# Hyperbolic attention in a four-engine pipeline: splits beside u, a later turn, two roots for heads 1 and 2

## The chip, the cores and the metric

The kernel runs on one core of a Trainium2 chip. The metric is the device time of one execution in microseconds (us). Engines are TensorE (PE in the profile; PEld its weight loads), VectorE (DVE), ScalarE (ACT), GpSimd (POOL) and the sync engine (SP), which only issues DMAs.

## What is computed

Two transformer layers on x of 8 x 512 rows of 128, each attention and feed-forward with a layer norm after. The change is in layer 0's attention, whose 16 heads are 8 wide and whose scores are hyperbolic distances:

```
q = project(q) * sigmoid(radial)         # project: x * tanh(c|x|) / (c|x|)
dist2 = |q|^2 + |k|^2 - 2 q.k
denom = max((1 - |q|^2) * (1 - |k|^2), EPS)
dist = arccosh(1 + 2 * dist2 / denom)
attn = softmax(-dist / sqrt(8));  out = attn @ project(v)
```

For each batch that is 16 x 512 x 512 distances. With u = dist2/denom, arccosh(1 + 2u) is either ln(1 + 2(u + sqrt(u^2 + u))) or 2 ln(sqrt(u) + sqrt(u + 1)).

## The kernel before

Queries are handled in 32 tiles. A tile is four heads of one batch against all its 512 x 512 pairs, so a batch is four tiles, g = 0 to 3, and `body` (one for each engine) runs once a tile. For each head j of the four, U[j], V[j], W[j] are 128 x 2048 in SBUF. The steps of a tile n:

- `head_r` (L1329, VectorE): r = 1/(1-|q|^2) * 1/(1-|k|^2) into U, four pieces of 128 x 512. Its first factor is a 1 MB broadcast load (`load_rq`, L366, SP queue) that waits for r of head 3 of the tile before, since it overwrites the same buffer.
- `head_u` (L1348, VectorE): U = max(scores, 0) * U; scores come from TensorE into PSUM (`scores`, L442).
- `head_v` (L1357, VectorE), for heads not in TWO_ROOTS: V = (U + 1) * U.
- `head_root` (L780, L782, L785, ScalarE): for a head in TWO_ROOTS two roots, V = sqrt(U) and U = sqrt(U + 1); else one, V = sqrt(V).
- `add` (L1069, GpSimd's DMA queue): V += U, 1 MB, by an accumulating DMA. r(j) of the next tile waits for it, as does the logarithm.
- `head_log` (L801) and a body later `head_exp` (L807), ScalarE, into W.
- `weigh` (L454, TensorE): products of W with V's rows; ScalarE's logarithm of the next tile overwrites W and waits for it.

I write r(0), u(1), add(0) for a step of one head. VectorE's body i makes r, u and v of tile i + 1, ScalarE's roots and logarithms of tile i and exponentials of tile i - 1, TensorE's scores of tile i + 1 and products of tile i - 1. Beside these run, for earlier rows, output projection, layer norm (`stats_a`, `layernorm_attention`, L1397, L1399), the turn of y1 (L484), its copy y_t (L1405), the feed-forward (L491, L498, L1409) and the second norm (`layernorm_ffn`, L1417); and, for the next batch, the norms of q and k (`norm_newton`, g = 0), their projection to the ball (`project_to_ball`, g = 1), and |q|^2, |k|^2 with the reciprocals (`ball_norms`, g = 2).

For the scores q and k are split in three bf16 parts each: `split_highs` (L1030, L1032), `split_middles` (L1038), `split_lows` (L1045 to L1050; a = 0 and a = 1 are q's and k's halves of the rows) and `split_scalars` (L1058 to L1064), all on GpSimd for the next batch. 1/(1-|q|^2) is turned by TensorE (`turn_rq`, L432), copied by ScalarE (`keep_rq`, L795), stored and loaded by SP (L359, L366). `turn_pair` (L347) transposes the rows by DMA for the scores.

The order on each engine is the order in which its `body` is written; semaphores alone tie engines together.

Of the kernel before, what the change touches and what calls it, by code (L numbers as in the profile page):

```python
# [45 lines left out]
QT = SEQ // P  # L46
# [6 lines left out]
TINY = 1e-18  # L53
TWO_ROOTS = (0, 1)
GATES_AT = (0, 0, 2)
# [7 lines left out]
def emit(nc, x, w_qkvb, b_qkv, w_o, b_o, b_b, curvature, radial, w_gate, w_up, w_down,  # L63
         w_qkv1, b_qkv1, b_q1, w_o1, b_o1, pos_emb, w1, w2, h1, h2, w3, ffn_scales, s3, out):
    with ExitStack() as ctx:
# [349 lines left out]
        def _(pe):  # L415
# [130 lines left out]
            def body(pe, i, has, g, pre, proj):  # L546
# [6 lines left out]
                if has(-6):  # L553
                    turn_y1(i - 6)
                    ffn_up(i - 6, evacuated)
                    ffn_gate(i - 6)
                if g == 2 and pre:
                    turn_rq((i - g) // QT + 1, i - 1 if has(-2) else 0)
                if has(-1):
# [3 lines left out]
                if has(-1):  # L563
                    weigh(i - 1, 1)
                if g == 3 and proj:
                    turn_x(i + 7, gated)
# [202 lines left out]
        def _(act):  # L769
# [83 lines left out]
            def body(act, i, has, g, pre, proj):  # L853
                for j in range(GH):
                    if has(0):
                        head_root(i, j)
                    if j == 3 and has(-7):
                        variance_root(i - 7, *NORM_B)
                    if j == 3 and has(-6):
                        variance_root(i - 6, *NORM_A)  # L860
                    if j == 3 and g == 0 and pre:
                        norm_root((i - g) // QT + 1)
# [7 lines left out]
                if has(-6):  # L870
                    silu(i - 6)
                if g == 2 and pre:
                    keep_rq((i - g) // QT + 1)
                for j in range(GH):
                    if has(0):
                        head_log(i, j)

            def last_root(count):
# [124 lines left out]
        def _(pool):  # L1003
# [100 lines left out]
            def body(pool, i, has, g, pre, proj):  # L1104
                b = (i - g) // QT + 1
                late = g == 2 and pre
                if late:
                    need(pool, "u_done", 8 * i + 8, alone=True)
                    split_highs(b, i - 3 if has(-4) else None)
                if has(0):  # L1110
                    add(i, 0)
                if late:
                    split_middles(b)
                if g > 1 and proj:
                    square_y(i + 6, g - 2)
                if g == 0 and has(-1) and has(7):
                    square_y(i + 7, 3)
                if late:
                    split_lows(b, 0, True)
                if has(0):  # L1120
                    add(i, 1)
                if late:
                    split_lows(b, 1, True)
                if g > 0 and proj:
                    residual(i + 7)
                if has(0):
                    add(i, 2)
                    add(i, 3)
                if g == 2 and pre:
                    split_scalars(b)  # L1130
                if has(0):
                    gather_v(i, g)
                if g == 3 and proj:
                    square_y(i + 7, 2)
                    residual(i + 8)
# [68 lines left out]
        def _(dve):  # L1204
# [284 lines left out]
            def body(dve, i, has, g, pre, proj):  # L1489
# [7 lines left out]
                if has(-7):  # L1497
                    layernorm_ffn(i - 7)
                if has(-6):
                    layernorm_attention(i - 6)  # L1500
                if has(1):
                    front(0)
                if has(-6):
# [15 lines left out]
                if has(1):  # L1519
                    front(2)  # L1520
                    head_u(i + 1, 2)
                if g == 3 and proj:
                    copy_x_turned(i + 7)
# [15 lines left out]
                if g == 3 and proj:  # L1539
                    copy_x_turned(last)  # L1540
                if has(1):
                    head_v(i + 1, 2)
                if g == 3 and proj:
# [295 lines left out]
```

## Time and profile before

| what | us |
|---|---|
| median of 3 runs | 1728.14 (1726.93 to 1731.4) |
| profiled execution, device time | 1724.19 |
| span of its profile | 1722.4 |
| VectorE busy | 1333.5 (77%) |
| ScalarE busy | 1150.8 (67%) |
| TensorE busy | 1088.1 (63%) |
| GpSimd busy | 485.5 (28%) |
| adds v += u, 128 issues, median to landing | 9.6 |
| row loads, 32 issues, median to landing | 5.4 |

The median is 4.0 above the profiled execution. Layer 0's pipeline takes about the first 1,170 us; then come its last tiles and layer 1. Busy shares are means over stages with different limits, so rows are read below from the pipeline alone. Of a row of the timeline the first number is the start from the span's beginning, the second the duration; the brackets tell how long the engine stood idle ahead of it and what ended that.

### The profile page before, as it was taken

How to read it: one execution, taken by the hardware profiler on the slowest of the kernel's cores; microseconds unless marked ns; L12 is line 12 of the kernel's file. 1: busy time of each engine (PE TensorE's matmuls, PEld its weight loads, DVE VectorE, ACT ScalarE, POOL GpSimd, SP SyncE). 2: the span in 40 equal slices, each digit the busy share in tenths (PEclk: the TensorE clock that was granted, in tenths of full speed). 3: DMA queues.
4: the chain of work that ended last, by engine and by line, in shares of the span. 5: the costliest groups of instructions: out<-in, count | busy, mean ns of one | idle time of the engine just before them, and what ended most of it. 6: DMA issues, size and time to landing. Idle time of an engine off the chain costs nothing. (4 is left out here: it accounts for less than half of the span.)

```text
span 1722.4 us, 12901 instructions
## 1 busy us (share of the span) xinstructions
PE 1088.1 (63%) x3638; PEld 474.3 (28%) x3638; DVE 1333.5 (77%) x2234; ACT 1150.8 (67%) x876; POOL 485.5 (28%) x460
## 2 busy tenths in 40 slices
PE   2254455665765676566566565566407988979897
PEld 1010111222222222222222222223204454454544
DVE  5887688899899889888888978753584968969721
ACT  1497997997999799799799799994103333333331
POOL 3114314214114212421411401110362452624400
PEclk8566676666766676667666676676757989999999
DMA  1776996897788888798688778871000000000000
GB/s 41 173 168 148 183 187 137 185 182 164 153 176 163 168 174 167 152 193 169 137 183 182 157 154 177 181 155 65 0 0 0 1 0 13 0 1 13 0 13 13
DMA packets 107077, 194.96 MB, mean 113 GB/s; under 512 B 74080, under 2 KB 85088, under 8 KB 86496
## 3 DMA queue, kind: packets, MB, share of 16 engines
q0 software_dynamic: 18432, 134.23, 38.2%
q1 hardware_dynamic: 88544, 59.55, 15.5%
q8 instruction: 43, 0.70, 0.2%
q14 instruction: 58, 0.48, 0.1%
HBM read 40.39 MB, written 2.36 MB: 25 GB/s over the span
## 5 line engine op out<-in xcount | busy, mean ns | idle before, releaser
L1348 DVE SCALAR_TENSOR_TENSOR u<-scores,u 128x1024 f32<-128x1024 f32 x256 | 301.3, 1219 | 77.5 <-PE scores L442 75.0
L454 PE MATMUL bc_pv<-w,v_group 128*9 128x512 f32 x1024 | 263.1, 663 | 46.3 <-ACT w L807 46.3
L1329 DVE TENSOR_SCALAR u<-recip_q_bc,recip_k 128x512 f32<-128x512 f32 x512 | 238.7, 529 | 35.9 <-DMA v<-u 30.3
L807 ACT ACTIVATE w<-w,curvature_sb 128x2048 f32<-128x2048 f32 x128 | 245.8, 1990 | 0.4
L442 PE MATMUL scores<-op_qk 64*128 64x512 bf16 x512 | 182.8, 476 | 96.1 <-DVE u L1348 86.2
L801 ACT ACTIVATE w<-v 128x2048 f32<-128x2048 f32 x128 | 234.2, 1898 | 0.7 <-DMA v<-u 0.3
L676 PE MATMUL scores<-u,qk_rows 128*128 128x512 f32 x512 | 221.5, 595 | 0.0
L1069 POOL DMA_DIRECT2D v<-u x128 | 114.9, 941 | 278.6 <-ACT u L782 213.0
L1357 DVE SCALAR_TENSOR_TENSOR v<-u 128x2048 f32<-128x2048 f32 x64 | 161.7, 2530 | 0.0
L785 ACT ACTIVATE v<-v 128x2048 f32<-128x2048 f32 x64 | 120.3, 1901 | 38.9 <-DVE v L1357 38.9
L676 PEld LDWEIGHTS scores<-u,qk_rows 128*128 128x128 f32 x512 | 98.0, 192 | 124.2 <-issue 122.7
L780 ACT ACTIVATE v<-u 128x2048 f32<-128x2048 f32 x64 | 121.8, 1903 | 10.7 <-DVE u L1348 10.3
L782 ACT ACTIVATE u<-u 128x2048 f32<-128x2048 f32 x64 | 122.3, 1911 | 2.1
L1076 POOL COPY v_group<-v_hat 128x144 f32<-128x144 f32 x32 | 11.1, 347 | 384.2 <-PE bc_pv L454 384.2
L454 PEld LDWEIGHTS bc_pv<-w,v_group 128*9 128x9 f32 x1024 | 47.1, 97 | 227.4 <-issue 174.3
L442 PEld LDWEIGHTS scores<-op_qk 64*128 64x128 bf16 x512 | 39.9, 103 | 232.3 <-issue 180.3
L325 POOL TENSOR_TENSOR recip_q_bc<-w 128x1024 f32<-128x1024 f32 x20 | 76.4, 3858 | 37.8 <-issue 37.8
L491 PE MATMUL wide<-y_t,w_up_sb 128*128 128x128 f32 x168 | 46.2, 448 | 61.3 <-DVE y_t L1405 61.3
L801 ACT ACT_TABLE_LOAD x32 | 41.1, 1283 | 59.8 <-PE bc_pv L454 59.4
L319 POOL TENSOR_TENSOR recip_q_bc<-w 128x1024 f32<-128x1024 f32 x20 | 50.5, 2538 | 92.8 <-DVE w L1615 59.0
L484 PE MATMUL small<-ident_f,y 128*128 128x128 f32 x28 | 13.3, 477 | 98.3 <-DVE y L1399 98.3
L930 ACT ACTIVATE u<-scores,qk_rows 128x512 f32<-128x512 f32 x32 | 22.0, 687 | 77.7 <-PE scores L676 77.6
(268 smaller groups left out, 1911.6 us busy)
## 6 DMA issues: line engine op xcount, KB each, us to landing
v<-u POOLq DMA_DIRECT2D x128, 1024.0 KB, 9.6
recip_q_bc<-recip_q_rows SPq DMA_DIRECT2D x32, 1024.0 KB, 5.4
op_qk<-qk_rows SPq DMA_TRANSPOSE x128, 4.8
qk_rows<-in_h SPq DMA_DIRECT2D x2, 1024.0 KB
out_x<-x_res SPq DMA_DIRECT2D x8, 256.0 KB, 2.2
x_in<-in_x SPq DMA_DIRECT2D x24, 64.0 KB, 3.5
qk_rows<-in_w SPq DMA_DIRECT2D x3, 256.0 KB
u<-in_x SPq DMA_DIRECT2D x8, 64.0 KB, 2.1
```

The source lines that it names most:

```text
L442: ins = nc.tensor.matmul(SC[half][:, c, :], OP[64 * e:64 * e + 64, p, 1, kt * P:(kt + 1) * P], OP[64 * e:64 * e + 64, p, 0, :], start=True ...
L454: ins = nc.tensor.matmul(BCPV[32 * j:32 * j + HD + 1, :], VG[:, kt, j, :], W[:, j, kt * SEQ:(kt + 1) * SEQ], start=(kt == 0), stop=(kt == ...
L676: ins = nc.tensor.matmul(FB[m], w[:, k, m * P:(m + 1) * P], src[:, half, k, :], start=(k == 0), stop=(k == 3))
L780: nc.scalar.activation(V[:, j, :], U[:, j, :], ACT.Sqrt).then_inc(S["first_root"], 1)
L782: nc.scalar.activation(U[:, j, :], U[:, j, :], ACT.Sqrt, bias=1.0).then_inc(S["roots_done"], 1)
L785: nc.scalar.activation(V[:, j, :], V[:, j, :], ACT.Sqrt).then_inc(S["roots_done"], 1)
L801: nc.scalar.activation(W[:, j, :], V[:, j, :], ACT.Ln, bias=0.0 if j in TWO_ROOTS else 1.0, scale=1.0 if j in TWO_ROOTS else 2.0).then_inc ...
L807: nc.scalar.activation(W[:, j, :], W[:, j, :], ACT.Exp, scale=NEGS2 if j in TWO_ROOTS else NEGS).then_inc(S["e_done"], 1)
L1069: nc.gpsimd.dma_start(V[:, j, :], U[:, j, :], accum_op=ALU.add).then_inc(S[f"added_{j}"], 16)
L1329: ins = nc.vector.tensor_scalar(U[:, j, kt * SEQ:(kt + 1) * SEQ], RAS[:, j, :], rb, 1.0 / EPS, ALU.mult, ALU.min)
L1348: nc.vector.scalar_tensor_tensor(u, SC[half][:].rearrange("p a b -> p (a b)"), 0.0, u, ALU.max, ALU.mult).then_inc(S["u_done"], 1)
L1357: nc.vector.scalar_tensor_tensor(V[:, j, :], U[:, j, :], 1.0, U[:, j, :], ALU.add, ALU.mult).then_inc(S["v_done"], 1)
```

## The change

TWO_ROOTS goes from heads 0, 1 to heads 1, 2. So v is now made for heads 0 and 3: v(0) right behind u(2), v(3) where it was. TensorE's `turn_rq` moves from ahead of both `weigh` behind the second, ScalarE's `keep_rq` from ahead of the logarithms between the second and the third. The splits leave the body g = 2, where they stood among the adds, for g = 1 and g = 2, each behind a wait for a certain r. VectorE's r(0) moves between the two layer norms, and ScalarE's root for the second norm ahead of the root of head 3.

```
-TWO_ROOTS = (0, 1)
+TWO_ROOTS = (1, 2)
...
-                if g == 2 and pre:
-                    turn_rq((i - g) // QT + 1, i - 1 if has(-2) else 0)
                 if has(-1):
                     weigh(i - 1, 0)
                 if has(1):
                     scores(i + 1, 1)
                 if has(-1):
                     weigh(i - 1, 1)
+                if g == 2 and pre:
+                    turn_rq((i - g) // QT + 1, i - 1 if has(-2) else 0)
...
                 for j in range(GH):
+                    if j == 3 and has(-7):
+                        variance_root(i - 7, *NORM_B)
                     if has(0):
                         head_root(i, j)
-                    if j == 3 and has(-7):
-                        variance_root(i - 7, *NORM_B)
...
-                if g == 2 and pre:
-                    keep_rq((i - g) // QT + 1)
                 for j in range(GH):
                     if has(0):
                         head_log(i, j)
+                    if j == 2 and g == 2 and pre:
+                        keep_rq((i - g) // QT + 1)
...
-                late = g == 2 and pre
-                if late:
-                    need(pool, "u_done", 8 * i + 8, alone=True)
-                    split_highs(b, i - 3 if has(-4) else None)
...
                     add(i, 2)
                     add(i, 3)
+                if g == 1 and pre:
+                    need(pool, "r_done", 4 * i + 6, alone=True)
+                    split_highs(b, i - 2 if has(-4) else None)
+                    need(pool, "r_done", 4 * i + 7, alone=True)
+                    split_middles(b)
                 if g == 2 and pre:
+                    need(pool, "r_done", 4 * i + 5, alone=True)
+                    split_lows(b, 1, True)
                     split_scalars(b)
                 if has(0):
                     gather_v(i, g)
+                if g == 1 and pre:
+                    need(pool, "r_done", 4 * i + 8, alone=True)
+                    split_lows(b, 0, True)
...
                     layernorm_ffn(i - 7)
+                if has(1):
+                    front(0)
                 if has(-6):
                     layernorm_attention(i - 6)
-                if has(1):
-                    front(0)
...
                     head_u(i + 1, 2)
+                    head_v(i + 1, 0)
...
-                if has(1):
-                    head_v(i + 1, 2)
```

GpSimd, the body g = 2 of the first batch, before: from the wait for u(3) to the wait for the reciprocals.

```order
L1030 CAST qk_rows<-y_hat 128x128x8
L1032 TENSOR_TENSOR y_hat<-y_hat,qk_rows 128x1024
L1069 DMA v<-u 128x2048
L1038 CAST qk_rows<-y_hat 128x128x8
L1018 TENSOR_TENSOR y_sq<-layer_turns 128x384
L1045 TENSOR_TENSOR qk_rows<-y_hat,qk_rows 128x64x8
L1048 COPY qk_rows<-qk_rows 128x64x8 x2
L1050 COPY qk_rows<-qk_rows 128x64x8
L1069 DMA v<-u 128x2048
```

The same engine, from the end of the body g = 1 on, after:

```order
L1030 CAST qk_rows<-y_hat 128x128x8
L1032 TENSOR_TENSOR y_hat<-y_hat,qk_rows 128x1024
L1038 CAST qk_rows<-y_hat 128x128x8
L1076 COPY v_group<-v_hat 128x144
L1045 TENSOR_TENSOR qk_rows<-y_hat,qk_rows 128x64x8
L1048 COPY qk_rows<-qk_rows 128x64x8 x2
L1050 COPY qk_rows<-qk_rows 128x64x8
L1069 DMA v<-u 128x2048
L1018 TENSOR_TENSOR y_sq<-layer_turns 128x384
```

Highs and middles now stand ahead of the gather of v, and one half of the lows ahead of the next tile's add(0); between the adds only squares and residual are left.

TensorE, a body g = 2: the turn (L432), products with V (L454), scores (L442) and the turn of the outputs (L463). Before:

```order
L498 MATMUL small<-y_t,w_gate_sb 128x128 x3
L432 MATMUL turn<-ident_f,recip_q 64x128
L454 MATMUL bc_pv<-w,v_group 9x512 x8
L442 MATMUL scores<-op_qk 128x512 x4
L454 MATMUL bc_pv<-w,v_group 9x512 x8
L442 MATMUL scores<-op_qk 128x512 x8
```

After:

```order
L498 MATMUL small<-y_t,w_gate_sb 128x128 x3
L454 MATMUL bc_pv<-w,v_group 9x512 x8
L442 MATMUL scores<-op_qk 128x512 x4
L454 MATMUL bc_pv<-w,v_group 9x512 x8
L432 MATMUL turn<-ident_f,recip_q 64x128
L442 MATMUL scores<-op_qk 128x512 x8
```

The turn passed both groups of products and the scores of head 1.

VectorE, an early body with g = 1: u(2) and r(3) in the first piece, the copies behind u(3) and the bias of x's projection in the second.

```order
 L1331 UNCONDITIONAL_BRANCH
 L1348 SCALAR_TENSOR_TENSOR u<-scores,u 128x1024 x2
+L1357 SCALAR_TENSOR_TENSOR v<-u 128x2048
 L1363 COPY o_t<-bc_pv 128x512
 L1329 TENSOR_SCALAR u<-recip_q_bc,recip_k 128x512 x4
@@ -239,5 +241,4 @@
 L1231 COPY x_t<-wide 128x128
 L1369 COPY o<-turn 128x4x36
-L1357 SCALAR_TENSOR_TENSOR v<-u 128x2048
 L1236 TENSOR_TENSOR layer_turns<-wide,b_qkv_sb 128x24x16
```

v of one head now stands between u(2) and r(3), and one of the two behind u(3) is gone.

## Rows read from the trace of the kernel before

**Rows 1.** Windows between r(0) of four tiles: stretch, length, busy of engines (instructions), TensorE's granted clock, DMA share, GB/s

```profile
629.71:660.98 31.27, 20.27 (x74) 8.30 (x74) 27.96 (x52) 31.04 (x22) 4.33 (x7) 0.66 0.84 169
660.98:695.95 34.97, 22.20 (x77) 8.86 (x77) 33.71 (x58) 31.34 (x22) 11.94 (x12) 0.65 0.81 160
695.95:735.73 39.78, 23.54 (x78) 9.20 (x78) 34.32 (x59) 30.55 (x21) 14.66 (x22) 0.63 0.75 158
735.73:769.68 33.95, 23.59 (x80) 9.55 (x80) 29.16 (x56) 30.76 (x22) 5.90 (x9) 0.70 0.87 186
```

**Rows 2.** Windows, one stretch of five batches, tiles 7 to 26

```profile
276.81:980.35 703.54, 441.51 (x1541) 176.78 (x1541) 627.83 (x1091) 619.10 (x417) 185.89 (x229) 0.66 0.81 167
```

**Rows 3.** Timeline of VectorE in the body g = 2: start, us, what

```profile
695.95 5.25 DVE L1329 TENSOR_SCALAR u<-recip_q_bc,recip_k 128x512 f32<-128x512 f32 x4
...
712.96 2.36 DVE L1348 SCALAR_TENSOR_TENSOR u<-scores,u 128x1024 f32<-128x1024 f32 x2 [4.23 <-PE scores L442]
```

**Rows 4.** By line, 200 to 1120 us: r, v, u; ns min/median/max of one

```profile
L1329 DVE TENSOR_SCALAR u<-recip_q_bc,recip_k x424: 416/481/3967, 210.8 to 1119.9; 128x512 f32<-128x512 f32 x142
L1357 DVE SCALAR_TENSOR_TENSOR v<-u x54: 2276/2292/3359, 201.0 to 1108.5; 128x2048 f32<-128x2048 f32 x54
L1348 DVE SCALAR_TENSOR_TENSOR u<-scores,u x210: 1207/1217/1225, 215.1 to 1117.1; 128x1024 f32<-128x1024 f32 x105
```

**Rows 5.** Timelines of TensorE and ScalarE in the body g = 2

```profile
706.35 0.42 PE L432 MATMUL turn<-ident_f,recip_q 128*64 128x128 f32 x1 [1.97 <-DVE recip_q L1314]
712.42 1.28 ACT L801 ACT_TABLE_LOAD   x1 [5.35 <-PE bc_pv L454]
```

**Rows 6.** By line, one DMA issue each: time of issue, then us to landing

```profile
L366 SPq DMA_DIRECT2D recip_q_bc<-recip_q_rows x1: 326/326/326, 649.0 to 649.0; - x1
DMA to landing us min/median/max: 5.6/5.6/5.6
L1069 POOL DMA_DIRECT2D v<-u x1: 857/857/857, 652.9 to 652.9; - x1
DMA to landing us min/median/max: 7.5/7.5/7.5
L347 SPq DMA_TRANSPOSE op_qk<-qk_rows x1: 2009/2009/2009, 670.7 to 670.7; - x1
DMA to landing us min/median/max: 6.7/6.7/6.7
L347 SPq DMA_TRANSPOSE op_qk<-qk_rows x1: 1202/1202/1202, 713.4 to 713.4; - x1
DMA to landing us min/median/max: 2.3/2.3/2.3
L366 SPq DMA_DIRECT2D recip_q_bc<-recip_q_rows x1: 342/342/342, 66.3 to 66.3; - x1
DMA to landing us min/median/max: 10.3/10.3/10.3
```

**Rows 7.** Windows: behind a row load's issue, behind an add's issue, the projection

```profile
649.00:649.90 0.90, 0.90 (x6) 0.86 (x5) 0.90 (x1) 0.90 (x1) 0.00 (x0) 0.50 0.00 0
687.57:689.00 1.43, 0.00 (x0) 0.00 (x0) 1.43 (x1) 0.17 (x1) 1.43 (x2) 0.50 0.08 21
665.02:670.30 5.28, 5.28 (x24) 1.50 (x23) 5.14 (x9) 5.00 (x5) 0.00 (x0) 0.87 1.00 208
```

**Rows 8.** Timeline of VectorE in the body g = 3

```profile
737.31 0.29 DVE L1405 COPY y_t<-small 128x128 f32<-128x128 f32 x1
...
745.24 2.36 DVE L1348 SCALAR_TENSOR_TENSOR u<-scores,u 128x1024 f32<-128x1024 f32 x2 [3.08 <-PE scores L442]
...
753.38 1.67 DVE L1329 TENSOR_SCALAR u<-recip_q_bc,recip_k 128x512 f32<-128x512 f32 x4
```

**Rows 9.** Timelines of ScalarE and GpSimd: a root that waited for v, its add

```profile
732.78 1.91 ACT L785 ACTIVATE v<-v 128x2048 f32<-128x2048 f32 x1 [1.00 <-DVE v L1357]
734.99 0.91 POOL L1069 DMA_DIRECT2D v<-u  x1 [1.11 <-ACT v L785]
```

More of the change, by code:

```diff
@@ L1105, in body @@
                 b = (i - g) // QT + 1
-                late = g == 2 and pre
-                if late:
-                    need(pool, "u_done", 8 * i + 8, alone=True)
-                    split_highs(b, i - 3 if has(-4) else None)
                 if has(0):
                     add(i, 0)
-                if late:
-                    split_middles(b)
                 if g > 1 and proj:
@@ L1117, in body @@
                     square_y(i + 7, 3)
-                if late:
-                    split_lows(b, 0, True)
                 if has(0):
                     add(i, 1)
-                if late:
-                    split_lows(b, 1, True)
                 if g > 0 and proj:
```

## The prediction

> **What bounds the kernel now.** I read the windows first. The first 1,170 us are a software pipeline over 32 query tiles. Nothing in the change touches the last 550 us, so the question is the time of a tile. I cut the trace where VectorE starts r of head 0. [rows 1] has four such stretches, bodies g = 0, 1, 2, 3 of one batch: 31.27, 34.97, 39.78 and 33.95 us, together 139.97, and ScalarE is busy about 31 us in each. The four alike lie in 703.54 us for five batches [rows 2]. So g = 2 is the dear body, and ScalarE alone would allow about 31.
>
> The timeline of VectorE comes next. In g = 2, r(0) takes 5.25 us where it takes 1.67 elsewhere, and u(1) waits 4.23 us for its scores [rows 3]. The reader should see two causes. First, the splits of q and k run on GpSimd just then, and r(0) is an operation from SBUF to SBUF: one piece of r stretches from 481 ns up to 3967 ns and v from 2292 up to 3359, while u, whose first operand is in PSUM, stays between 1207 and 1225 [rows 4]. Second, TensorE stands still 1.97 us ahead of the turn of 1/(1-|q|^2), and behind it in its queue are the products with V and the scores that u(1) wants; ScalarE, whose logarithms wait for those products, then stands 5.35 us [rows 5].
>
> **Splits and turn.** In g = 2 the change takes 3.58 us (5.25 - 1.67) off r(0) and, with the turn behind the products, most of the 4.23. The splits themselves are not fewer. Highs follow r(1), middles r(2), lows of k r(3), lows of q the next r(0). The work beside them is 2.3 us of u and in g = 1 another 1.1 of SiLU read from PSUM, against 3.2, 2.2, 2.9 and 2.9 us of splits (estimates from the spans of these GpSimd operations, which the old order shows stretched or not). What sticks out may hit r(2), v(0) and y1; I charge 0.3 us in g = 1 and 0.4 in g = 2. Lows of k now stand ahead of the next add(0) on GpSimd's queue, and delay its issue by about 3 us, but that add has to wait for the row load anyway (below).
>
> **Two roots for heads 1 and 2.** Root instructions stay six a tile. But v(0) of 2.20 us now stands on VectorE between u(2) and r(3), where v(2) stood after r(3) and u(3). VectorE does no more work, yet what follows r(3) comes 2.2 us later. That is the load of 1/(1-|q|^2) rows for the next tile: the sync queue issues it as r(3) ends. The adds v += u wait behind it. [rows 6] shows this: row load issued at 649.0, add(0) at 652.9, landed 7.5 us later, at 660.4, so 11.4 us from the issue of the load. And r(0) of the next tile waits for add(0), as U is its source. At present the sum is below what VectorE and ScalarE need; with 2.2 us more it is not.
>
> **r(0) between the norms.** Where VectorE stood 0.67 to 1.56 us for a root, r(0) covers it, but y1 then comes after r(0), and its turn, which r(0) hid, lies open: about 0.6 us. Between the two I count nothing gained on VectorE; y1 is later by up to 1 us if r(0) has to wait.
>
> **The loop that I expect to set the time.** From r(0) to u(1): r(0) 1.6, the norm to y1 0.55, turn of y1 0.48 and its semaphores 0.07, so y_t at 2.7 us. From y_t to u(1) it is 745.24 - 737.31 = 7.93 us (up, gate, products of heads 0 and 1, scores) [rows 8]. Sum 10.6. In g = 1 VectorE's own work is longer: 2.7 + 0.2 + u(0) 2.27 + the projection 5.28 (the stretch from 665.02 to 670.30) + r(1) 1.7 = 12.15 [rows 7]. From u(1) to r(3) it is 8.14 now (753.38 - 745.24), 7.95 without the copy of x that only g = 3 has [rows 8]; plus v(0) 2.20, plus r(3) 1.67 and 0.07 to the issue: 11.9, 12.1 in g = 3. From the issue of the row load to add(0) landed 11.4 as above, if both transposes that follow the load also go ahead of the add. The second is issued 1.6 us after the load, and add(0) now comes at the same time as the load: v(0) to the end of its root and the add's issue is 2.2 us (732.78 to 734.99 for another head) [rows 9], and v(0) to the end of r(3) also 2.2. So the add may slip in ahead of the transposes: 10.2 at the low end, the load's 1.0 and 3.6 and the add's 5.1 and 0.4. I take the middle, 10.8.
>
> That gives 33.3 (g = 0), 12.15 + 0.3 + 11.9 + 10.8 = 35.1 (g = 1), 33.7 (g = 2), 33.5 (g = 3): **135.6 us a batch**. Against 139.97 the body g = 2 gains 6.1, g = 0 loses 2.0 and the others move by half a microsecond. Five batches at 135.6 are 678, so **25.5 us** less than 703.54. At 10.2 and 11.4 it would be 37.5 and 13.5.
>
> Ends of the pipeline. At the start v(0) of tile 0 comes only after all four u, so the first add is issued some 12 us later; r(0) of tile 1, which now waits for a row load, starts about 3 us late, and tile 2 some 5. The bodies without a feed-forward part then have no y_t chain and run at ScalarE's 31 to 33 us, two of them shorter than now by 5 and 3, and the first g = 2 by 7: by tile 7 about 8 us ahead. Tile 27's body gains 2.5; tiles 28 to 30, without splits, lose 2.3 together, and the last v(0) 0.7. Sum: 25.5 + 8 + 2.5 - 2.3 - 0.7 = **33 us**. From the profiled execution's 1724.2 this is 1691; its median run is 1728.14, so 1695.
>
> **A rule weighed.** The transpose issued at 670.7 with adds in flight took 6.7 us to land and the one issued at 713.4, with none, 2.3; the row load issued at 66.3, also into adds, took 10.3 against 5.6 [rows 6]. So a newcomer on the other queue can be held up by what is in progress. The Trainium skill, DMA: Bandwidth & Descriptors, section on queues, rings and completion order, says that each DMA engine takes turns between its queues packet by packet. The transpose speaks against that rule here; the load of 10.3 us, about twice its usual time, speaks for it.
>
> **Rivals.**
> 1. The two queues share the engines at once. Then the load (3.6 us of data) and add(0) (5.1, an estimate: 7.5 less 1.45 to its first data, 0.4 to its semaphore and 0.5 of waiting) are both through 8.7 us after the load's first data, which is 1.0 after its issue: 10.1 with the 0.4 to its semaphore, at the low end of my term. With the transposes' data fully behind the add, and nothing of GpSimd's splits felt, four bodies make 132.1, and the kernel 1672 to 1676. That is the rule's result.
> 2. The loop through DMA does not close, since r(0) gets its add in time, and ScalarE is the bound. Its 31 us a body plus 0.4 for the products, and VectorE's 33 us in g = 1, give 127 a batch: 1650. For it: the DMA engines are busy only 75 to 87% [rows 1]. Against it: the order of load and adds is fixed by r(3) and root(0), and both depend on v(0).
> 3. **Slower:** add(0) overtakes the row load. The load's first data come 3.2 to 3.4 us after v(0) (2.2 + 0.07 + 0.96), the add's 3.7 (2.2 + 1.45, the engines of the DMA stand still from 649.00 to 649.90 behind the issue of a load, and all but still from 687.57 to 689.00 behind that of an add [rows 7]; the last tenth is an estimate). If the add is first, the load waits for it, as at 66.3, and then alternates with add(1): landed some 12.5 us after the add's start, so 16.6 after v(0) against 13.1. That is 3.5 us in each body but g = 1, where lows of k hold the add back: 18 bodies, 63 us, 1758. It decides from 0.3 to 0.5 us: a slightly later r(3), behind a late copy of the head sums, is enough. The break-even with before is about 1.4 us in each of 24 bodies.
> 4. No gain beyond g = 2's stretched r: the other bodies lose what the waits give (v(0) stretched by the gather, y1 late by lows of q, 11.4 as the term): 138.5 a batch, 1715 to 1726.
>
> **How the numbers follow.** Forecast 0.52 (1682 to 1708), rival 1 0.15, rival 2 0.08, rival 3 0.09, rival 4 0.16, a third of it inside 0.3%, which is about what a measurement of this kernel can tell from no change (5 us), and a little of it slower. So faster 0.82, same 0.07, slower 0.11. The likeliest gives 1695 us. To hold 8 in 10 the range takes in the forecast, rival 1 and most of rival 4: 1668 to 1722. Rivals 2 and 3 are left out.
>
> **What would show each step.** In the changed profile: every piece of r near 481 ns and no 4 us one (splits); no wait of TensorE ahead of the turn, and ScalarE's 5.35 gone (turn); VectorE idle ahead of r(0), ended by the DMA v<-u, some 0.5 to 3 us in most bodies (the loop); stretches near 33.3, 35.1, 33.7, 33.5; an idle 0.6 us ahead of the copy of y_t; issue of the row load to landing still 5 to 6 us (rival 3: 10 and more). I am wrong if r(0) never waits for a DMA, or if a body g = 0 is still at 31 us; and on the wrong side if row loads land late.

## The result and the profile after

| kernel | median, us | ratio to before |
|---|---|---|
| before, same chip and calls | 1727.5 (1724.68 to 1731.4) | |
| changed | 1822.5 (1810.35 to 1830.69) | 1.054 [1.048, 1.061] |

The changed kernel is 95 us slower, outside the range on record and on the other side. The profiled span is 1828.9 us against 1722.4. Tile 7's r(0) starts at 293.45 (before 276.81), so 16.6 us were lost by then. The windows between r(0) of tiles 17 to 21, and the five batches of [rows 2], show most of the rest (columns as in [rows 1]):

```profile
690.52:725.22 34.70, 20.35 (x74) 8.31 (x74) 28.20 (x52) 34.02 (x26) 6.89 (x7) 0.65 0.82 161
725.22:761.88 36.66, 22.73 (x77) 8.96 (x77) 32.62 (x57) 30.03 (x21) 13.09 (x14) 0.64 0.81 169
761.88:797.49 35.61, 22.63 (x78) 9.05 (x78) 31.75 (x58) 30.48 (x22) 8.45 (x14) 0.64 0.85 154
797.49:850.16 52.67, 24.81 (x80) 9.48 (x80) 29.74 (x54) 29.05 (x18) 7.13 (x10) 0.63 0.94 121
293.45:1072.15 778.70, 448.84 (x1542) 179.72 (x1542) 609.37 (x1091) 619.37 (x417) 173.21 (x223) 0.64 0.84 151
```

In this batch g = 2 fell from 39.78 to 35.61, but g = 3 rose from 33.95 to 52.67: the times of its DMA packets add up to a larger share (0.94), and they move less (121 GB/s against 186). Over five batches 75.2 us were added. The bodies g = 0, 1, 2, 3 take 35.7, 36.0, 39.7 and 44.4 us in the mean of tiles 7 to 26; before, 31.8, 35.5, 39.5 and 33.8.

Two parts did what they are for. By line, 200 to 1120 us, a piece of r takes at most 1284 ns where it took 3967 [rows 4]; and in the body g = 2 TensorE's turn waits for nothing, though ScalarE's table load still waits for the products, 3.61 us instead of 5.35 [rows 5]:

```profile
L1329 DVE TENSOR_SCALAR u<-recip_q_bc,recip_k x376: 417/479/1284, 211.6 to 1114.2; 128x512 f32<-128x512 f32 x188
```

```profile
777.19 0.30 PE L432 MATMUL turn<-ident_f,recip_q 128*64 128x128 f32 x1
...
772.85 1.28 ACT L801 ACT_TABLE_LOAD   x1 [3.61 <-PE bc_pv L454]
```

The loss shows in the groups of the page. VectorE's r, ScalarE's logarithm and TensorE's turn of y1 wait, and GpSimd's residual, which never waited before:

```profile
L1329 DVE TENSOR_SCALAR u<-recip_q_bc,recip_k 128x512 f32<-128x512 f32 x512 | 220.3, 492 | 187.9 <-DMA v<-u 186.0
L801 ACT ACTIVATE w<-v 128x2048 f32<-128x2048 f32 x128 | 236.6, 1901 | 72.7 <-DMA v<-u 68.5
L484 PE MATMUL small<-ident_f,y 128*128 128x128 f32 x28 | 13.3, 475 | 199.6 <-DVE y L1399 199.6
L1012 POOL TENSOR_TENSOR x_res<-x_in,b_ob_sb 128x128 f32<-128x128 f32 x24 | 26.8, 1118 | 123.8 <-DMA x_in<-in_x 123.8
```

Before, r waited 30.3 us for the adds, the logarithm 0.3, the turn of y1 98.3. Now follow one place, the end of the body g = 2. The sync queue issues row load, two transposes and the x load; GpSimd issues add(0) and add(1). By line, each issue and its landing, and each engine's wait:

```profile
L366 SPq DMA_DIRECT2D recip_q_bc<-recip_q_rows x1: 335/335/335, 785.3 to 785.3; - x1
DMA to landing us min/median/max: 6.1/6.1/6.1
L1069 POOL DMA_DIRECT2D v<-u x1: 875/875/875, 785.3 to 785.3; - x1
DMA to landing us min/median/max: 12.1/12.1/12.1
L347 SPq DMA_TRANSPOSE op_qk<-qk_rows x1: 1199/1199/1199, 785.7 to 785.7; - x1
DMA to landing us min/median/max: 28.3/28.3/28.3
L347 SPq DMA_TRANSPOSE op_qk<-qk_rows x1: 1319/1319/1319, 787.2 to 787.2; - x1
DMA to landing us min/median/max: 33.0/33.0/33.0
L354 SPq DMA_DIRECT2D x_in<-in_x x1: 887/887/887, 788.7 to 788.7; - x1
DMA to landing us min/median/max: 32.0/32.0/32.0
L1069 POOL DMA_DIRECT2D v<-u x1: 857/857/857, 791.6 to 791.6; - x1
DMA to landing us min/median/max: 28.7/28.7/28.7
```

Against [rows 6], where add(0) came 3.9 us behind the load, both are now issued at 785.3. The load is hardly touched (6.1 against 5.6) and the add waits for it (12.1 against 7.5). But the two transposes behind the load, which took 5.7 and 5.0 us before, take 28.3 and 33.0. The timelines of GpSimd and VectorE show who pays:

```profile
785.27 0.88 POOL L1069 DMA_DIRECT2D v<-u  x1 [7.50 <-ACT v L785]
...
791.58 0.86 POOL L1069 DMA_DIRECT2D v<-u  x1
820.74 0.45 POOL L1012 TENSOR_TENSOR x_res<-x_in,b_ob_sb 128x128 f32<-128x128 f32 x1 [28.30 <-DMA x_in<-in_x]
821.14 1.80 POOL L1069 DMA_DIRECT2D v<-u  x2
```

```profile
797.49 1.68 DVE L1329 TENSOR_SCALAR u<-recip_q_bc,recip_k 128x512 f32<-128x512 f32 x4 [1.87 <-DMA v<-u]
...
820.36 2.14 DVE L1329 TENSOR_SCALAR u<-recip_q_bc,recip_k 128x512 f32<-128x512 f32 x4 [17.62 <-DMA v<-u]
```

The x load is issued behind the transposes on their queue, the residual waits for it, and the residual stands ahead of add(2) and add(3) on GpSimd: they are issued 35.9 us after add(0). r(1) meanwhile stands 17.62 us for add(1), which no residual held back: it was issued at 791.6 and itself took 28.7 us. The DMA view of that stretch, 797.49 to 820.36 (queue: packets, MB, share of 16 engines' time):

```profile
DMA  9256799992129499459279719988991933922996
...
DMA packets 1509, 1.33 MB, mean 58 GB/s; under 512 B 1263, under 2 KB 1391, under 8 KB 1391
...
q1 hardware_dynamic: 1375, 0.36, 77.5%
q0 software_dynamic: 133, 0.96, 37.2%
```

The kernel before, 655 to 672.9, with adds alone. Its two transposes were through by then: of the sync queue 1130 packets went from 652.9 to 655 and 8 from there to 672.9.

```profile
DMA packets 516, 3.78 MB, mean 211 GB/s; under 512 B 56, under 2 KB 56, under 8 KB 56
...
q0 software_dynamic: 506, 3.75, 102.0%
```

A packet of the adds' queue (q0) took 0.58 us in the mean before (1.02 x 16 x 17.9 / 506) and 1.02 now (0.372 x 16 x 22.87 / 133). The times of packets overlap, so that the shares add up to over 100%, and the first line, busy tenths in 40 slices of the stretch, goes down to 1: the engines are not occupied all the time, but they carry about a quarter.

A body g = 0 of the same kernel looks different. Here load and add(0) also meet (issued at 713.34 and 713.32), and both transposes take 26.7 us. From 720 to 738:

```profile
DMA packets 990, 3.80 MB, mean 211 GB/s; under 512 B 542, under 2 KB 542, under 8 KB 542
...
q0 software_dynamic: 494, 3.65, 97.5%
q1 hardware_dynamic: 494, 0.13, 5.3%
```

About one small packet goes for each one of the adds, and the adds move on almost as they do alone, 3.65 MB in 18 us against 3.75 in 17.9. The transposes land as the last add does, and this body and the next take 34.7 and 36.7 us, close to the 34.7 and 34.5 that they take where no transpose is late (tiles 17 and 18 of the run with the transposes first, below): late transposes by themselves cost little there. No x load stands behind them in a body g = 0. But its absence does not protect: the bodies after tiles 5 and 13 were long too (47.2 and 38.1), with a transpose of 38.5 and 31.1 us.

Over the whole changed kernel the distance of add(0) from the row load sorts the bodies. Where it is within 0.7 us (16 bodies), the slower of the two transposes behind the load takes 11.5 to 38.5 us. Where it is 2.5 to 4.3 us (14 bodies), none takes over 6.6.

### The profile page after: what moved, and what is told of

It reads as the page before. It is cut to its first block, busy times and chain, and to the rows that moved or that the text cites. A ratio compares the mean times of both kernels' runs of the same rounds, so it can differ in the third digit from the quotient of the medians.

```text
span 1828.9 us, 12901 instructions
## 1 busy us (share of the span) xinstructions
PE 1105.8 (60%) x3638; PEld 480.7 (26%) x3638; DVE 1311.3 (72%) x2234; ACT 1151.4 (63%) x876; POOL 471.2 (26%) x460
## 4 chain that ended last, share of the span: by engine, by line
DMA 27%; DVE 27%; PE 22%; issue 11%; POOL 6%; ACT 5%; SPq 2%; DVEq 0%; ACTq 0%; POOLq 0%
DMA op_qk<-qk_rows 10%; DMA v<-u 9%; DMA x_in<-in_x 8%; DVE u L1329 6%; PE bc_pv L454 5%; PE scores L676 5%; DVE u L1348 5%; POOL recip_q_bc L325 4%; DVE v L1357 3%; SPq L347 1%; PE scores L442 1%; PE scores L657 1%; ACT w L807 1%; DVE w L1669 1%; DVE w L1668 1%
## 5 line engine op out<-in xcount | busy, mean ns | idle before, releaser
L1329 DVE TENSOR_SCALAR u<-recip_q_bc,recip_k 128x512 f32<-128x512 f32 x512 | 220.3, 492 | 187.9 <-DMA v<-u 186.0
L454 PE MATMUL bc_pv<-w,v_group 128*9 128x512 f32 x1024 | 260.1, 658 | 51.3 <-ACT w L807 51.3
L442 PE MATMUL scores<-op_qk 64*128 64x512 bf16 x512 | 190.9, 493 | 124.9 <-DVE u L1348 96.0
L1357 DVE SCALAR_TENSOR_TENSOR v<-u 128x2048 f32<-128x2048 f32 x64 | 156.0, 2440 | 0.1
L442 PEld LDWEIGHTS scores<-op_qk 64*128 64x128 bf16 x512 | 40.4, 104 | 263.0 <-issue 182.3
L454 PEld LDWEIGHTS bc_pv<-w,v_group 128*9 128x9 f32 x1024 | 46.8, 96 | 230.5 <-issue 170.5
L425 PE MATMUL wide<-w_qkvb_sb,x_t 128*128 128x512 f32 x48 | 49.0, 1124 | 40.6 <-DVE x_t L1231 40.6
```

What stands on the lines that cost most here:

```text
L442: ins = nc.tensor.matmul(SC[half][:, c, :], OP[64 * e:64 * e + 64, p, 1, kt * P:(kt + 1) * P], OP[64 * e:64 * e + 64, p, 0, :], start=True ...
L454: ins = nc.tensor.matmul(BCPV[32 * j:32 * j + HD + 1, :], VG[:, kt, j, :], W[:, j, kt * SEQ:(kt + 1) * SEQ], start=(kt == 0), stop=(kt == ...
L1329: ins = nc.vector.tensor_scalar(U[:, j, kt * SEQ:(kt + 1) * SEQ], RAS[:, j, :], rb, 1.0 / EPS, ALU.mult, ALU.min)
L1357: nc.vector.scalar_tensor_tensor(V[:, j, :], U[:, j, :], 1.0, U[:, j, :], ALU.add, ALU.mult).then_inc(S["v_done"], 1)
```

## Experiments

The theories. **C**, collision: the roots part makes row load and add(0) coincide, and the transposes behind the load meet the add. **L**, longer loop: v(0) lengthens the way r(0), u(1), v(0), row load, add(0), r(0) in each body. **S**: the new waits of the splits. Before, in the comparisons of each four, had medians of 1727.85, 1727.23 and 1727.89 us.

**Add(0) after the transposes.** The changed kernel, add(0) of a tile also waiting for the next tile's transposes:

```
             def add(n, j, n_has_next=True):
                 need(pool, "roots_done", 4 * n + j + 1, alone=True)
+                if j == 0 and n_has_next:
+                    need(pool, "turned_1", 32 * n + 64, alone=True)
```

> The changed kernel with one wait more: add(0) of a tile is not issued before the two transposes behind the row load have landed. Theory C (collision): what costs is that add(0) now enters the DMA engines while these transposes and the load of x are still in them, and they then crawl (landing up to 38.5 us after the issue, 6.7 before). Then the wait, though it only delays an add, makes the kernel faster: 1680 to 1710 us, no transpose over 8 us. Theory L (the loop through v(0), row load and add(0) is simply longer than I counted): the added wait makes it slower still, 1830 or more. Theory S (the splits' waits on GpSimd hold up adds and gather): unchanged, 1800 to 1830.

1810.25 us, ratio 1.048 [1.045, 1.052]. The time is in the range of S, and neither C's nor L's, so by itself it decides nothing; the trace says more. No transpose over 9.5 us, no x load over 5.3, the residual waits 0.0: the crawl is gone. But add(0) is now late in every body, 6.8 to 7.4 us behind the row load, and the loop pays nearly all of it back: bodies of 37.0 to 38.2 us, 755.3 for five batches. In the list of waits (count, longest):

```profile
POOL v L1071 <- DMA op_qk<-qk_rows: 197.3, 22, 22.5
```

So a cure by waiting is worth 12 us, and a later add(0) is paid for in the loop, as L has it.

**Without the roots part.**

```
-TWO_ROOTS = (1, 2)
+TWO_ROOTS = (0, 1)
...
                     head_u(i + 1, 2)
-                    head_v(i + 1, 0)
...
                 if g == 3 and proj:
                     copy_x_turned(last)
+                if has(1):
+                    head_v(i + 1, 2)
```

> The changed kernel without its roots part: two roots for heads 0 and 1, v(2) and v(3) where they were; splits, turn and r between the norms as changed. C and L: the add comes some 4 us behind the row load as before, so no crawl, and the stretched r and the wait for the turn are gone: 1680 to 1700 us, bodies g = 2 near 34. S: about 1800 to 1830, as the splits are placed as in the changed kernel.

1690.66 us, ratio 0.978 [0.975, 0.982]: 132 us below the changed kernel and 37 below before. S falls.

**The roots part alone** on the kernel before.

```
-TWO_ROOTS = (0, 1)
+TWO_ROOTS = (1, 2)
...
                     head_u(i + 1, 2)
+                    head_v(i + 1, 0)
...
-                if has(1):
-                    head_v(i + 1, 2)
```

> The kernel before with the roots part alone: two roots for heads 1 and 2, v(0) behind u(2), v(3) where it was. C: crawling transposes in the bodies in which GpSimd has no splits ahead of the add: 1770 to 1850 us. L: 1780 to 1850 too, but with transposes landing within 8 us. S: 1720 to 1735, no loss.

1854.42 us, ratio 1.074 [1.066, 1.081]: 127 us slower than before. That is a little above the range that C and L both gave. Transposes take up to 30.6 us, as C says, and the residual waits 118.4 us. The whole loss comes from this part; the others only softened it.

**v(0) behind r(3).** The changed kernel with

```
                     head_u(i + 1, 2)
-                    head_v(i + 1, 0)
...
                     front(3)
+                    head_v(i + 1, 0)
                     head_u(i + 1, 3)
```

> The changed kernel with v(0) behind r(3) instead of ahead of it, so that the row load is issued 2.2 us earlier against add(0). C: the add again comes some 4.4 us behind the load (0 in the changed kernel, 3.9 to 4.3 before), when the transposes are nearly through: 1680 to 1705 us. L: v(0) is still ahead of u(3) and of the roots, so at most the 2.2 us a tile come back: 1750 to 1780. S: 1800 to 1830.

1733.36 us, ratio 1.004 [1.003, 1.006]. Both theories missed: C had 1680 to 1705, L 1750 to 1780. The load is ahead again by 4.4 us and no transpose takes over 8.2, and 89 us come back. Not all of it is the gap's, as the row load also no longer waits for v(0): from u(1) to its issue it is 9.7 us against 11.9. Still the time is 43 us above the kernel without the roots part. ScalarE's one-root heads now wait 108.9 us for v in all, against 32.6 in that kernel.

**Residual behind the adds.** The changed kernel, GpSimd's `residual(i + 7)` moved:

```
-                if g > 0 and proj:
-                    residual(i + 7)
                 if has(0):
                     add(i, 2)
                     add(i, 3)
+                if g > 0 and proj:
+                    residual(i + 7)
```

> The changed kernel with GpSimd's residual behind add(2) and add(3) instead of ahead of them, so that a late x load holds no add back. Nothing is done about the transposes. If the harm of the collision is the queue of GpSimd (the residual waits 123.8 us in six places there, and add(2), add(3) come 33 to 39 us behind add(0)), those bodies fall from 45 to 52 us to the 35 to 38 of their neighbours: five bodies by 10 to 12, so 1750 to 1775. If the late transposes themselves hold the scores back (VectorE's u(0), u(1) of the tile after), the bodies stay above 44 and the time stays over 1800.

1866.68 us, ratio 1.082 [1.075, 1.088]: the first expectation missed, and the second, over 1800, did not foresee that it would get 44 us worse. The longest transpose is now 49.0 us (38.5 before this edit). The four adds follow each other without a gap, in which the small packets could have caught up (this reading was not tried by itself); the residual then waits 162.2 us in all, and it stands ahead of the next body's add(0) instead. Timeline of GpSimd:

```profile
534.44 0.45 POOL L1012 TENSOR_TENSOR x_res<-x_in,b_ob_sb 128x128 f32<-128x128 f32 x1 [38.99 <-DMA x_in<-in_x]
```

The wait of the residual is a place where the crawl is felt, not its cause.

**Transposes ahead of the row load**, the changed kernel with the sync queue alone reordered:

```
-                if has(1):
-                    turn_pair(i + 1, 1)
...
                 if has(2):
+                    turn_pair(i + 2, 1)
                     load_rq(i + 2)
```

> The changed kernel with the sync queue's two transposes of the pair of heads 2 and 3 issued just ahead of the row load instead of just behind it; VectorE, ScalarE, TensorE and GpSimd are as in the changed kernel. Theory C (collision of small transpose packets with the add's): no transpose over 10 us to landing, no wait of 30 us, GpSimd's wait of the residual for the x load under 30 us in all, so the 60 to 90 us that the bodies over 40 us cost are back: 1735 to 1765. What then still is above 1690.7 of the kernel without the roots part is theory L, the longer loop through v(0), row load and add(0), 31 bodies by 1.5 to 2.4 us, 45 to 75. If the time came below 1715, the collision would be all of it; if it stays over 1800, another small transfer (x load) crawls in the transposes' place.

1729.17 us, ratio 1.001 [0.999, 1.002]: 93 us back by an order of the same issues, a little more than the 60 to 90 expected. All other engines have the same program as the changed kernel, and row load and add(0) still meet (issued within 0.7 us of each other in most bodies g = 0 and 2). Lines of L347 and L1012, then the five batches:

```profile
L347 SPq DMA_TRANSPOSE op_qk<-qk_rows x128: 1189/1260/2912, 47.1 to 1101.3; - x128
...
DMA to landing us min/median/max: 2.3/2.4/8.2
```

```profile
L1012 POOL TENSOR_TENSOR x_res<-x_in,b_ob_sb 128x128 f32<-128x128 f32 x24 | 29.3, 1222 | 23.3 <-DMA x_in<-in_x 23.3
```

```profile
275.83:977.18 701.35, 440.19 (x1542) 178.64 (x1542) 608.28 (x1093) 618.68 (x419) 176.88 (x223) 0.68 0.79 168
```

C is settled as far as the order goes: late transposes behind a load that meets the add cost 93 us, or more, as the new order has a price of its own. The bodies g = 0, 1, 2, 3 take 34.5, 34.6, 35.0 and 36.1 us against 35.7, 36.0, 39.7 and 44.4, so most of it comes back in g = 2 and 3. The x load was late in g = 2.

Load and add(0) still share the engines. From 720 to 727, where the load was issued 0.65 us after the add and took 9.9 us (the add 10.2), the queues went packet for packet:

```profile
q0 software_dynamic: 113, 0.93, 67.6%
q1 hardware_dynamic: 112, 0.92, 32.4%
```

In the mean of five bodies g = 2 the load takes 8.6 us instead of 6.4, and up to four transposes of 1.26 us now stand ahead of its issue. What is left, 39 us above the kernel without the roots part, has no late transposes in it, but this sharing and this order, besides the longer way that is L. The chain of waits shows that way in one body, from up and gate to the add that lets r(0) go (short pieces left out):

```profile
628.68 1.65 PE wide L491 x6
630.33 1.28 PE small L498 x6
631.61 4.69 PE bc_pv L454 x16
637.34 0.74 issue
638.08 1.22 DVE u L1348
640.26 1.14 DVE u L1329 x3
...
644.28 2.29 DVE v L1357
646.59 1.92 ACT v L785
648.80 11.42 DMA v<-u
660.74 1.27 DVE u L1329 x3
```

**The same reorder without the roots part**: against the kernel of 1690.66 us,

```
-                if has(1):
-                    turn_pair(i + 1, 1)
...
+                    turn_pair(i + 2, 1)
                     load_rq(i + 2)
```

> The kernel without the roots part (1690.7) and with the same move of the two transposes ahead of the row load. In it add(0) is issued 2.8 to 4.3 us behind the row load, so nothing collides; the transposes (about 1.6 us of the queue's time) leave the stretch between the load's issue and add(0)'s data. If that stretch bounds its bodies, 0.5 to 1 us a body, 15 to 25 us less: 1665 to 1676. If the row load is only issued later because the transposes' issue stands ahead of it, or the bodies are bound elsewhere, 1688 to 1700.

1699.01 us, ratio 0.983 [0.980, 0.987]; its intervals and those of 0.978 overlap, so no gain and perhaps a loss of 8 us. Where nothing collides, the order is worth nothing. This kernel and the one of 1729.17 us differ in the roots part alone, with the transposes first in both. So the roots part costs 30 us in that order; the 39 above also has the order in it.

**Splits and turn alone**: without the roots part, and r(0) again behind both norms, with ScalarE's root for the second norm back behind head 3's.

```
                 for j in range(GH):
+                    if has(0):
+                        head_root(i, j)
                     if j == 3 and has(-7):
                         variance_root(i - 7, *NORM_B)
-                    if has(0):
-                        head_root(i, j)
...
                 if has(-7):
                     layernorm_ffn(i - 7)
-                if has(1):
-                    front(0)
                 if has(-6):
                     layernorm_attention(i - 6)
+                if has(1):
+                    front(0)
```

> The kernel before with the splits and the turn alone: roots as before, r of head 0 behind both layer norms as before, ScalarE's root of the second norm behind head 3's root as before. The prediction counted splits and turn at 7.2 us in each body g = 2 (3.58 off r and most of 4.23 off u(1)), six bodies, less 0.3 in g = 1: 37 to 42 us, so 1686 to 1691, and the move of r(0) at nothing. If r(0) between the norms brings part of the 37 us of the kernel without the roots part, this one is at 1695 to 1710; if that move cost time, below 1686.

1675.34 us, ratio 0.968 [0.965, 0.971], the fastest of all. So r(0) between the norms, with the root's move that goes with it, costs 15 us; the two were not tried apart. The groups of the turn of y1, first without the roots part, then with r(0) back as well:

```profile
L484 PE MATMUL small<-ident_f,y 128*128 128x128 f32 x28 | 13.3, 475 | 145.7 <-DVE y L1399 145.7
```

```profile
L484 PE MATMUL small<-ident_f,y 128*128 128x128 f32 x28 | 13.3, 475 | 94.2 <-DVE y L1399 94.2
```

y1 stands behind an r(0) that waits for its add, and TensorE waits for y1 51 us longer in all. The five batches of the fastest kernel:

```profile
266.92:931.58 664.66, 442.23 (x1541) 176.37 (x1541) 599.73 (x1092) 614.92 (x415) 173.48 (x222) 0.67 0.84 176
```

**The splits alone** on the kernel before.

```
-                late = g == 2 and pre
-                if late:
-                    need(pool, "u_done", 8 * i + 8, alone=True)
-                    split_highs(b, i - 3 if has(-4) else None)
...
+                if g == 1 and pre:
+                    need(pool, "r_done", 4 * i + 6, alone=True)
+                    split_highs(b, i - 2 if has(-4) else None)
...
```

> The kernel before with the new place of the splits alone. By the sum of the prediction the stretched r of body g = 2 (3.58 us, six of them, 21.5 us) goes, and up to 0.3 us in g = 1 is lost: 1704 to 1710 against 1727.2. If u(1)'s wait of 4.23 us in that body is set by the late start of r(0) and not by the turn, as much as half of it goes too: 1692 to 1700. If the four stretches of r were hidden behind the wait for the scores, 1720 and more.

1697.44 us, ratio 0.984 [0.981, 0.987]: more than the stretched r, in the range for an r(0) that also sets u(1)'s wait.

**The turn alone** on the kernel before.

```
-                if g == 2 and pre:
-                    turn_rq((i - g) // QT + 1, i - 1 if has(-2) else 0)
...
                     weigh(i - 1, 1)
+                if g == 2 and pre:
+                    turn_rq((i - g) // QT + 1, i - 1 if has(-2) else 0)
...
                         head_log(i, j)
+                    if j == 2 and g == 2 and pre:
+                        keep_rq((i - g) // QT + 1)
```

> The kernel before with the later turn of 1/(1-|q|^2) alone. It takes TensorE's 1.97 us ahead of the turn out of six bodies g = 2, and with it most of u(1)'s 4.23: 12 to 25 us by the sum of the prediction, 1702 to 1715. If r of head 0, stretched to 5.25 us by the splits that are left where they were, keeps the body long anyway, only 0 to 8 us: 1719 to 1727. The two parts together measured 51.9 us (1675.3 against 1727.2); if this run and the one with the splits alone fall short of that in sum, each hid the other's gain.

1706.49 us, ratio 0.988 [0.985, 0.990]. The two, 30.5 and 21.4 us, add up to the 51.9 measured together. The mean body g = 2 is 39.5 before, 36.6 with the splits, 35.9 with the turn, 32.8 with both. The splits also take 1.9 us from g = 1 (35.5 to 33.7).

**Transposes first and r(0) behind both norms**: against the kernel of 1729.17 us, with ScalarE's root moved back as well,

```
-                if has(1):
-                    front(0)
                 if has(-6):
                     layernorm_attention(i - 6)
+                if has(1):
+                    front(0)
```

> The changed kernel with the transposes ahead of the row load and r(0) again behind both norms. Against the kernel with the transposes ahead (1729.2) it shows what r(0) between the norms costs when the loop through v(0), row load and add(0) sets the time; between the kernels without the roots part the same move cost 15.3 us (1690.7 against 1675.3). In a loop r(0) to r(0) an earlier start of r(0) is a gain of up to the norm's 0.5 us a body for u(0), and a later y1 a loss: if u(1)'s scores, through y1, are in the loop, this run gains 10 to 20 us: 1709 to 1719; if the adds of the body before set r(0) in most bodies, r(0) waits for them wherever it stands, 1724 to 1732. What then is left above 1675.3 is the price of the one-root v(0) on the way to the row load, without a collision.

1715.97 us, ratio 0.993 [0.991, 0.996]. The r part costs 13 us here as well, and the one-root v(0) on the way to the row load, together with the order of the transposes, 41 (1715.97 - 1675.34).

**y1 first.** Splits and turn alone, with `layernorm_attention` ahead of `layernorm_ffn` and its root ahead of the other on ScalarE.

```
+                if has(-6):
+                    layernorm_attention(i - 6)
                 if has(-7):
                     layernorm_ffn(i - 7)
-                if has(-6):
-                    layernorm_attention(i - 6)
```

> The best kernel so far (splits and turn alone, 1675.3) with the attention norm, which makes y1, ahead of the feed-forward norm on VectorE, and its root ahead of the other on ScalarE. If the way y1, its turn, y_t, up, gate, products, scores, u(1) bounds its bodies (u(1) waits 4.87 us for scores in one of tile 16, the norm's wait for a root of 0.7 to 1.5 us stands ahead of y1), each of the 20 to 24 bodies with both norms gains 0.4 to 1.0 us: 1653 to 1667. If another engine takes over at once (ScalarE with 31 us a body of 32 to 35), 1668 to 1677.

1678.48 us, ratio 0.971 [0.968, 0.973]. No gain: u of all heads waits 56.9 us for scores in all, against 57.2 without that edit. The half microsecond of a norm is not what bounds that kernel.

The parts as runs gave them, in us: splits -30, turn -21, r(0) between the norms +13 to +15, v(0) ahead of the row load +38 to +41 with the transposes' new order in it (+30 without), and +93 from there to the changed kernel. Either way round (15 and 38, or 13 and 41) they sum to 95. Each of the last three is counted from the kernel at which the one ahead of it ends, so that this sum has to come out; what the runs do show by adding up is splits and turn.

## Why the prediction was wrong

**Splits and turn**: right in kind, too small. The text counted up to 7.8 us in each of six bodies g = 2 and a loss of 0.3 in g = 1, some 40 to 45 us; both together measured 51.9. Body g = 2 is shorter by 6.7, and most of the rest is g = 1, which the splits' new place made shorter by 2, not longer by 0.3: in the kernel before they began at its end, at 684.02 in the batch of [rows 1].

**r(0) between the norms**: priced at "nothing gained on VectorE" and 0.6 us for the open turn. It costs 13 to 15 us. From r(0) to u(1) the starts in the timelines, with splits and turn in, give 9.9 to 10.1 us with r(0) behind the norms (g = 0, 2, 3, mean of tiles 8 to 26) and 11.1 to 11.4 between them. The sum had 10.6 for it, against 9.4 to 9.6 in g = 3 and 0 of the kernel before, and never set the two side by side as the price of this edit.

**The loop** was the right one, and its first two terms held where nothing late came in. From r(0) to u(1) 10.6, in g = 1 12.15: the changed kernel has 10.84 in g = 0 and 12.13 in g = 1 (means of tiles 7 to 26, as all that follow). From u(1) to the row load 11.9: 11.88, 11.91 and 11.88 in g = 0, 1, 2. In g = 3, for which the text took 10.6 and 12.1, the late adds made them 17.2 and 14.4. The failing step is the third term, issue of the row load to r(0). Its text says: "the add may slip in ahead of the transposes: 10.2 at the low end". It took the coincidence as a possible gain, with only two cases, transposes wholly ahead or wholly behind. In g = 0 and 2 they went together instead. The term measured 12.96, 11.92, 16.14 and 12.78 in the four bodies where the text took 10.8. With the late transposes taken away by the reorder it is 11.8, 10.6, 11.3 and 12.8, 11.6 in the mean, beyond the upper bound of 11.4. In g = 3 add(0) does not even come with the load, as the text had it for every body, but 4.3 us behind. The third term alone is 3.3 us too short over the four bodies, the first one 1.1: 140.3 us and not 135.6, no better than the 139.97 of before. Even without late transposes there was no gain to be had.

**The start** went the other way too. The text had it 8 us ahead by tile 7, and it was 16.6 behind. Nearly all of that is one body, from r(0) of tile 5 to r(0) of tile 6: 47.2 us (211.64 to 258.83) against 31.1, with transposes of 22.3 and 38.5 us in it.

**What the text left out** is what stands behind the transposes. The x load follows them on the sync queue, the residual waits for it on GpSimd, and add(2) and add(3) wait behind the residual. No term and no rival followed that line, though [rows 6] held the hint: a transpose issued into adds in flight took 6.7 us instead of 2.3. This line is not the only one. add(1), ahead of the residual, took 28.7 us itself, and with the residual moved behind the adds the kernel lost another 44 us. The runs do not split the loss between the two.

**Rival 1** (the queues share the engines at once) was true of the wrong pair. In the changed kernel load and add(0) do not share: the load kept its 6.1 us, the add waited. The transposes and the adds do, and what the text priced as 20 us of gain is most of the loss. The prediction let a transpose of 6.7 us speak against the rule of the Trainium skill (DMA: Bandwidth & Descriptors, queues, rings and completion order), that an engine takes turns between its queues packet by packet. The 494 small packets against 494 of the adds fit that rule, as do the 113 and 112 of load and add with the transposes first. By the same section of the Trainium skill's page a packet typically holds 9 to 17 descriptors; the counts here are of the profile's packets. Taking turns does not account for the stretch at 58 GB/s, in which ten packets of the sync queue went for each one of the adds, and both crept (28.3 and 33.0 us for the transposes, 28.7 for the add). Why the engines carry so little there stays open.

**Rival 2** (ScalarE the bound) fell: r waits for adds in the changed kernel, 186.0 us in all. **Rival 3** had the sign, by another mechanism: it wanted row loads landing after 10 us and more, but their median is 5.9 us and the longest 9.9; what is late is behind the load. **Rival 4** (nothing gained beyond r of g = 2; 138.5 a batch, 1715 to 1726) comes near the kernel with the transposes first, 140.3 and 1729 us, and not this one. The chance of slower, 0.11, hung on rival 3 but for 0.02; the coincidence that rival 3 looked at, within half a microsecond, deserved a case for every transfer near it.

## What to carry to other kernels

When an edit makes two transfers start together that used to be 4 us apart, list everything queued near them and follow each to the engine that waits for it and to what stands behind that wait. Put small transfers ahead of a large one on their queue, or keep the gap. Here that order was worth 93 us where the two met and nothing where they did not, and a wait that held the add back until the transposes had landed was worth 12. And cost a reordering by the way round the loop on both sides of the edit: v(0), 2.2 us of work put two steps earlier, cost 30 us by itself and over 120 with what it made meet.

## What the runs showed of the hardware

- The gap decided. With add(0) issued within 0.7 us of the row load, the slower of the two transposes right behind the load took 11.5 to 38.5 us (16 bodies); with 2.5 to 4.3 us between them none took over 6.6 (14 bodies of the same run). Between 0.7 and 2.5 us nothing was measured.
- In one such meeting, from 720 to 738, packets of the transposes and of the adds went about one for one, 494 of each queue, and the adds moved 3.65 MB in 18 us (3.75 in 17.9 alone). In another, from 797.5 to 820.4, all together moved 58 GB/s. An x load of 64 KB stood behind the transposes there, but two bodies without one were long as well; what makes such a stretch so slow is not shown.
- Ahead of the row load the same transposes had a median of 2.4 us. 82 of the 128 are issued there with no add in flight (median 2.4 us), 46 with one or more (4.1).
- Of two 1 MB transfers of different queues issued together, one ran to its end first (load 6.1 us, add 12.1), and in the kernel with the transposes first a load issued 0.65 us after the add took 9.9 us and shared with it packet for packet. Why it is once so and once otherwise was not tried; nor whether the transposes' packet size or their being transposes is what matters.
